# The scan's product of state and C on GpSimd: one operation of 736 columns, or two of 368

## What was changed

The product is issued as two operations of 128x368. The first waits for the scan of the first half of its step, the second for that of the second half. The second alone tells the other engines that the product is there.

```diff
             def output_term(t):
 
                 seg, i = t // NSTEP, t % NSTEP
-                pool.wait_ge(s("scanned"), 2 * (t + 1))
                 if t >= NRING:
                     pool.wait_ge(s("y_added"), t - NRING + 1)
-                nc.gpsimd.tensor_tensor(hcbuf[t % NRING], hbuf[t % NRING], c4(seg).unsqueeze(1).to_broadcast([128, 2, G]),
-                                        ALU.mult).then_inc(s("hc_ready"), 1)
+                for h in range(2):
+                    pool.wait_ge(s("scanned"), 2 * t + h + 1)
+                    ins = nc.gpsimd.tensor_tensor(hcbuf[t % NRING][:, h, :], hbuf[t % NRING][:, h, :], c4(seg), ALU.mult)
+                ins.then_inc(s("hc_ready"), 1)
```

## The program it belongs to

```python
def step(h, t):
    dt_t, B_t, C_t, u_t = t
    h = h * jnp.exp(dt_t[:, :, None] * A) + (dt_t * u_t)[:, :, None] * B_t[:, None, :]
    y = jnp.einsum('bds,bs->bd', h, C_t)
    return (h, y)
h0 = jnp.zeros((Bsz, D_INNER, D_STATE), x.dtype)
xs = (dt.transpose(1, 0, 2), Bm.transpose(1, 0, 2), Cm.transpose(1, 0, 2), u.transpose(1, 0, 2))
_, ys = jax.lax.scan(step, h0, xs)
```

## Where the time went without the edit

| what | value |
|---|---|
| median of 3 runs | 977.73 us (976.96 to 979.43) |
| the profiled execution's own time | 977.99 us |
| its span | 976.2 us |
| VectorE (DVE) busy | 780.8 us (80%) |
| TensorE (PE) busy | 769.4 us (79%) |
| GpSimd (POOL) busy | 579.8 us (59%) |
| ScalarE (ACT) busy | 481.8 us (49%) |
| the scan's stretch, first to last product | about 420 to 882 us |

### One profiled run, no edit

The page is one execution under the profiler, slowest core; times in us unless marked ns, Lnnn a source line. Parts: engine busy times, 40 slices in busy tenths (PEclk is TensorE's granted clock), DMA queues, the critical chain, the costliest instruction groups (busy, mean ns, idle before and its releaser), DMA issues.

```text
span 976.2 us, 11375 instructions
## 1 busy us (share of the span) xinstructions
PE 769.4 (79%) x3741; PEld 291.7 (30%) x3741; DVE 780.8 (80%) x1114; ACT 481.8 (49%) x943; POOL 579.8 (59%) x375
## 2 busy tenths in 40 slices
PE   7886455579799999578787778888887887878895
PEld 4443232257334344111121111111111111114463
DVE  1236899989544436899999999999999999995476
ACT  1347330236466647656555555555554544444652
POOL 0021298656411000189999999999999999881100
PEclk9998587659899999766778986566557657569898
DMA  9110000000000000110110101101101011000002
GB/s 387 82 64 1 1 0 0 0 1 3 1 1 1 2 1 1 46 36 11 48 26 21 47 19 29 47 7 41 37 10 47 22 26 47 1 0 1 1 1 47
DMA packets 19929, 28.45 MB, mean 29 GB/s; under 512 B 9759, under 2 KB 18975, under 8 KB 19103
## 3 DMA queue, kind: packets, MB, share of 16 engines
q1 hardware_dynamic: 19871, 27.73, 9.5%
HBM read 13.02 MB, written 1.13 MB: 14 GB/s over the span
## 4 chain that ended last, share of the span: by engine, by line
PE 35%; DVE 33%; issue 15%; POOL 7%; ACT 7%; SPq 1%; DMA 1%; DVEq 0%; POOLq 0%; ACTq 0%
DVE pair_arrays L1929 14%; DVE pair_arrays L1913 5%; PE PS L635 4%; POOL pair_arrays L1496 4%; PE PS L469 4%; DVE pair_arrays L1665 3%; PE PS L824 3%; ACT PS L984 2%; PE PS L806 2%; PE PS L796 2%; ACT pair_arrays L984 2%; DVE big L1679 2%; PE PS L926 2%; PE PS L572 1%; SPq L441 1%
## 5 line engine op out<-in xcount | busy, mean ns | idle before, releaser
L1496 POOL TENSOR_TENSOR pair_arrays<-pair_arrays 128x736 f32<-128x736 f32 x192 | 332.2, 1745 | 22.1 <-DVE pair_arrays L1929 21.7
L984 ACT ACTIVATE PS<-PS,A_negative 128x368 f32<-128x368 f32 x384 | 191.7, 538 | 120.8 <-PE PS L806 119.9
L1929 DVE TENSOR_TENSOR_SCAN pair_arrays<-PS,scan_carry,pair_arrays 128x368 f32<-128x368 f32 x256 | 236.7, 968 | 0.3
L824 PE MATMUL PS<-pair_arrays,weights 128*32 128x368 f32 x768 | 135.3, 690 | 4.7 <-POOL pair_arrays L1496 4.6
L1913 DVE TENSOR_TENSOR pair_arrays<-pair_arrays,PS 128x736 f32<-128x736 f32 x144 | 129.3, 898 | 5.5 <-PE PS L796 5.3
L1929 DVE TENSOR_TENSOR_SCAN pair_arrays<-PS,pair_arrays 128x368 f32<-128x368 f32 x128 | 110.4, 907 | 1.9 <-ACT PS L984 1.9
L1504 POOL TENSOR_TENSOR pair_arrays<-pair_arrays,token_weights 128x736 f32<-128x736 f32 x48 | 84.0, 1750 | 18.9 <-DVE big L1890 18.9
L796 PE MATMUL PS<-spread_rows,token_weights 96*128 96x368 bf16 x192 | 61.7, 412 | 39.4 <-DVE pair_arrays L1913 25.3
L1398 POOL TENSOR_TENSOR big<-pair_arrays 128x1104 f32<-128x1104 f32 (+12 forms) x21 | 49.1, 2349 | 69.0 <-DVE pair_arrays L1650 39.5
L796 PE MATMUL PS<-pair_arrays,token_weights 96*128 96x368 bf16 x192 | 67.6, 447 | 28.0 <-DVE pair_arrays L1913 21.7
L529 PE MATMUL PS<-big,weights 128*128 128x368 f32 (+12 forms) x126 | 54.0, 591 | 33.6 <-DVE big L1679 32.5
(11 more groups left out here) (207 smaller groups left out, 1134.1 us busy)
## 6 DMA issues: line engine op xcount, KB each, us to landing
big<-in_x SPq DMA_DIRECT2D x4, 2048.0 KB, 17.4
spread_rows<-pair_arrays SPq DMA_DIRECT2D x96, 46.0 KB, 1.9
pair_arrays<-pair_arrays SPq DMA_DIRECT2D x96, 46.0 KB, 1.9
spread_rows<-big SPq DMA_DIRECT2D x48, 46.0 KB, 1.9
pair_arrays<-big SPq DMA_DIRECT2D x48, 46.0 KB, 1.9
weights<-in_wts SPq DMA_DIRECT2D x1, 2171.5 KB, 17.9
big<-in_wexp SPq DMA_DIRECT2D x1, 1536.0 KB, 6.6
out_h<-big SPq DMA_DIRECT2D x8, 128.0 KB
```

Of the source, the lines that this page charges most:

```text
L824: last = nc.tensor.matmul(PS[r:r + DB, seg % 2, 0:G], w("ysel")[:, (i // 2) * DB:(i // 2 + 1) * DB], hcbuf[t % NRING][:, h, :], start=Fals ...
L984: return nc.scalar.activation(o, i, fn, **kw)
L1496: nc.gpsimd.tensor_tensor(hcbuf[t % NRING], hbuf[t % NRING], c4(seg).unsqueeze(1).to_broadcast([128, 2, G]), ALU.mult).then_inc(s("hc_read ...
L1929: nc.vector.tensor_tensor_scan(hbuf[t % NRING][:, h, :], PS[:, 4 + 2 * (t % 2) + h, 0:G], bx[t % NRING][:, h, :], carry[:, a:a + 1] if k e ...
```

## On the chip

The kernel now needs 0.72% more time.

| what | before | after |
|---|---|---|
| median | 977.75 us (976.96 to 979.43, 4 runs) | 985.02 us (984.12 to 985.21, 4 runs) |
| ratio to before | | 1.0072, 95% interval 1.0059 to 1.0085 |
| span of the profiled execution | 976.2 us | 983.1 us |
| GpSimd busy | 579.8 us | 605.3 us |

The account below looks back on a forecast made before the run. GpSimd was taken to bound the scan's first third, VectorE with GpSimd close behind the rest. About 12 us lost in segments, less some 0.8 us at the end and as much at waits, net about 10: 987 us, range 976.5 to 991.

Parts of the forecast that it names:

- The price of a half: GpSimd products in the scan: a half takes 0.92 us from start to start, a product 1.85 instead of 1.71.
- GpSimd's need of a segment as the new limit: Scan: sixteen products add 2.3 us, so GpSimd needs about 39.4 us a segment and becomes the limit throughout.
- What a segment took before: Scan before the change: 37.7 us for four segments, 38.7 for eight; rising to 39.4 costs about 12 us.
- Who set the pace before: Scan before the change: GpSimd bounds the first third; VectorE, with GpSimd close behind, the rest.
- What the early start gives back: Some 0.8 us at the scan's end, about as much where GpSimd waits for a scan.
- halves as cheap as the neighbouring splits of 368 columns: GpSimd halves cost 0.78 us, a product 1.56, time about 973 us; chance of faster by over 0.3%: 0.12.
- TensorE held up by a later product whatever GpSimd's load: Rival from the experiments, in the scan: about 7 us stay between split and whole with GpSimd relieved; no chance given.

Follow-up runs that it names:

- the split alone: The changed kernel with both half products behind one wait for both halves of the scan, timed against the kernel before: 989.46 us, ratio 1.0132.
- the changed kernel with GpSimd relieved: The changed kernel without the second half of GpSimd's input term in every fourth scan step, timed against the kernel before: 981.09 us, ratio 1.0045.

## Looking back

### Why the prediction was right on the cause, and what it missed

The prediction was 987 us within 976.5 to 991; measured were 985.02 us. The main cause of the loss is the fixed part of 192 more GpSimd operations on an engine that had next to no room: a product of two halves takes 1.85 us from start to start instead of 1.71, and GpSimd then works without a pause (80.00 us busy in the 80 from 570 to 650 us, 76.27 before). With 192 one-column products added behind whole products, and nothing split, the kernel took 988.18 us. With half of the input term that GpSimd makes in every fourth step left out, 3.1 us of its work in a segment, split and whole products took 981.09 and 980.73 us: the difference of 7.3 us was down to 0.4.

- **The price of a half.** Taken from three forms that lie on one line (731 ns at 256 columns, 1745 at 736, 4850 at 2208), it was to be 0.92 us from start to start. It was 0.92. The Trainium skill, in "GPSIMD Engine Reference", section "3.1 Elementwise — side-by-side cycle accounting", has 4497 ns for two f32 inputs of 2048 columns, 2.20 ns a column; the trace agrees with 4850 ns at 2208, 2.20 too.
- **GpSimd's need of a segment as the new limit.** It was summed up to 39.4 us from 16 products, 4 input terms and 4 splits of 368 columns. (The work before was put at 37.1 us; its own terms give 37.2.) Measured: 39.42 us a segment (16 of the scan's 192 steps) over segments 1 to 10 of 12.
- **What a segment took before: a mis-sized term.** The loss was forecast as 4 segments from 37.7 to 39.4 us and 8 from 38.7 to 39.4, 6.8 and 5.6 us, about 12 together. The 38.7 was an average over a stretch that ended with the scan's tail. In fact segments 1 to 4 took 37.92 us, segments 5 to 10 took 39.18, and the last two 75.0 together. The loss was 4 x 1.50 = 6.0 us, 6 x 0.24 = 1.4 us, and 0.1 us in the last two: 7.6 us in place of 12. In segments 5 to 10 VectorE was already busy 38.8 of 39.18 us, so GpSimd's 39.4 was hardly more. In the last two GpSimd was not the limit that it was forecast to be throughout: in the changed kernel it still waited for VectorE there four times, 0.3 to 0.6 us each.
- **Who set the pace before.** The prediction had GpSimd as the bound of the first third and VectorE behind it. Both were busy nearly all of the time there, 148.88 and 148.00 of 151.68 us, and with 3.1 us of GpSimd's work a segment left out, these segments went only from 37.92 to 37.78 us. So VectorE's path was as much a limit as GpSimd; the granted clock was lower in that run (0.60 against 0.80 in this stretch), and what it took away is not known.
- **What the early start gives back: the other mis-sized term.** The first half of a product waits only for the first half of its scan. For this 1.6 us was named, half of it at the end and half at the few places where GpSimd waited for a scan. Against the kernel before, 0.8 us came back in the first products of the scan, and nothing at the end. Against the same split with both halves behind one wait, which took 989.46 us, the early start is worth about 5 us: in the scan 0.9 at its start, 0.28 in each of ten segments, and 1.8 in the last two. At the very end VectorE's finish waited 2.37 us for TensorE, against 3.98 without the early start and 2.73 in the kernel before.

The forecast of 12 us before anything comes back stands close to the 12.4 that the split alone cost. That is in part luck. The forecast had no waits of GpSimd in it, while the split alone ran at 39.70 us a segment, above GpSimd's bare 39.4, since GpSimd then also waits; and it took segments 5 to 10 before as faster than they were.

- **The rival, halves as cheap as the neighbouring splits of 368 columns (0.78 us).** It did not hold: those kept 0.76 us from start to start beside halves of 0.92 in the same trace. They read one operand as bf16 in place of f32; that this is the reason is not shown.
- **The rival, TensorE held up by a later product whatever GpSimd's load.** TensorE did wait more (38.7 us to 50.2 us for products), but in the changed kernel with GpSimd relieved that wait was 3.6 us, and split against whole products cost 0.4 us. The wait is the likely way of the delay to VectorE, not its source.

### What to carry to other kernels

Before an operation is split so that its first half can start earlier, compare the fixed part of one operation, times the number of operations, with the engine's idle time in that stage; the engine is the limit once its work passes what the others take, even if its share over the run reads 59%. Take the fixed part from forms of several sizes that are already in the trace, by spacing of starts, and do not borrow the price of an operation with other operand types. Measure the pace of each stretch for itself: here an average over a stage that ended in a tail hid that six of its eight segments had little left to lose. An early start has a value where the engine still catches up, and was worth 5 us of 12 here.

### What the runs showed of the hardware that was not expected

Taking work from GpSimd made the kernel before slower, 977.08 to 980.73 us. The mean granted clock of TensorE in the scan's stretch went from 0.69 to 0.60 of full speed, while TensorE was busy 391.85 us instead of 379.75, with its waits for products nearly gone (34.4 us to 5.7, between 421 and 880 us). The clock was at its lower level, 1.2 GHz, behind the scan: it was granted at 0.51 from 884 to 890 us, against 1.00 before, and the eight matmuls there took 5.27 us instead of 2.74. So the time that one engine saves can come together with a loss in the clock of another. That the relief caused the lower clock is not shown, nor how much it cost in the scan itself.

On GpSimd a product of one column took 0.14 to 0.15 us from start to start behind one of 736 columns, close to the extra cost of a second half (two halves 1.85 us, one whole 1.70 to 1.71).
